# Thirteen unused matmuls of the identity on TensorE at the start of a decoder layer

### What does this kernel compute?

```python
def reference(x, ctx_768, W_qkv, W_out, Wq, bq, Wk, bk, Wv, bv, expert_sel, keys, values):
    x = _layernorm(x + attn(x, W_qkv, W_out))          # softmax(q k^T / 4 + window mask) v, then W_out
    x = _layernorm(x + xattn(x, ctx_768, Wq, bq, Wk, bk, Wv, bv))
    x = _layernorm(x + experts(x, expert_sel, keys, values))   # sigmoid gates, top 4 of 32
    return x
```

### What was edited?

Ten matmuls of the identity with itself are put between the wait on the identity and the first transposes, and three more between the wait on the query weights and the first queries' projection. They write columns 0 to 127 of `bank_s[1]`, which nothing reads before the first scores overwrite it.

```diff
             pe.wait_ge(ident_ready, 1)
+            for i in range(10):
+                pe.matmul(bank_s[1][:, 0:P], ident[:], ident[:], start=True, stop=True)
             front_xt(0)
             pe.wait_ge(wqkv_in[0], 16)
+            for i in range(3):
+                pe.matmul(bank_s[1][:, 0:P], ident[:], ident[:], start=True, stop=True)
             front_q(0)
             pe.wait_ge(wqkv_in[1], 16)
             front_k(0)
```

### Where does the old version spend its time?

How to read it: one execution, slowest core, us unless ns; L and a number is a source line. 1 busy time by engine, 2 the same in 40 slices (tenths; PEclk the granted TensorE clock), 3 DMA queues, 4 the chain that set the end, 5 groups by cost and what they waited for, 6 DMA issues and landing times.

```text
span 444.3 us, 12192 instructions
## 1 busy us (share of the span) xinstructions
PE 358.0 (81%) x3638; PEld 264.4 (60%) x3639; DVE 281.9 (63%) x824; ACT 239.0 (54%) x910; POOL 211.7 (48%) x242
## 2 busy tenths in 40 slices
PE   5789999999999999999888765989888898982000
PEld 3656866687777777777665432976555566650000
DVE  3335453477788787778877777776565565651596
ACT  2263764586786868778682222545454554540035
POOL 7222232132755737476574364677555565655000
PEclk9799999999999999999896965999999999997555
DMA  6411526026354363625461126465444555533994
GB/s 181 120 49 22 166 54 162 25 60 162 110 154 154 108 173 118 184 71 143 155 207 56 61 84 179 156 190 135 124 130 144 150 149 155 159 124 107 399 374 142
DMA packets 58800, 62.17 MB, mean 140 GB/s; under 512 B 16312, under 2 KB 51471, under 8 KB 58763
## 3 DMA queue, kind: packets, MB, share of 16 engines
q1 hardware_dynamic: 51851, 44.37, 35.6%
q0 software_dynamic: 6912, 17.35, 10.9%
HBM read 33.83 MB, written 25.26 MB: 133 GB/s over the span
## 4 chain that ended last, share of the span: by engine, by line
PE 38%; issue 17%; DVE 13%; POOL 12%; SPq 12%; DMA 4%; ACT 2%; POOLq 1%; ACTq 0%; DVEq 0%
SPq L466 9%; POOL pb L553 6%; POOL rows L564 6%; PE bank_m L1051 4%; PE bank_t L728 3%; PE bank_s L718 3%; PE bank_m L685 3%; PE bank_o L745 2%; PE bank_m L1030 2%; PE bank_m L694 2%; PE bank_s L989 2%; PE bank_t L1030 2%; DMA keys_sb<-parts 2%; SPq L311 1%; PE bank_m L677 1%
## 5 line engine op out<-in xcount | busy, mean ns | idle before, releaser
L553 POOL TENSOR_TENSOR pb<-pb,rs 128x512 f32<-128x512 f32 (+1 forms) x64 | 59.7, 933 | 112.9 <-DVE rs L1348 112.7
L1105 ACT ACTIVATE pb<-bank_s,mx 128x128 f32<-128x128 f32 (+1 forms) x256 | 87.0, 354 | 16.6 <-DVE mx L1341 15.9
L564 POOL DMA_INDIRECT rows<-xs,slot x56 | 55.5, 991 | 24.7 <-issue 13.9
L1114 ACT ACTIVATE pt<-bank_t 128x512 f32<-128x512 f32 (+1 forms) x64 | 38.4, 600 | 40.8 <-PE bank_t L728 40.6
L1105 ACT ACTIVATION_READ_ACCUMULATOR pb<-bank_s,mx 128x1 f32 x256 | 52.8, 206 | 0.0
L728 PE MATMUL bank_t<-ident,pb 128*128 128x128 f32 (+1 forms) x256 | 41.3, 285 | 6.3 <-POOL pb L553 4.5
L602 POOL DMA_INDIRECT parts<-qx,xs x34 | 33.4, 983 | 23.4 <-DVE qx L1723 15.0
L1341 DVE TENSOR_REDUCE mx<-bank_s 128x4 f32<-128x512 f32 (+1 forms) x64 | 38.7, 607 | 7.5 <-PE bank_s L718 7.5
L718 PE MATMUL bank_s<-kt,qx 64*128 64x128 f32 (+1 forms) x512 | 37.3, 283 | 1.5 <-DMA qx<-qt 1.4
L718 PEld LDWEIGHTS bank_s<-kt,qx 64*128 64x128 f32 x512 | 36.5, 200 | 2.6 <-DMA qx<-qt 1.9
L728 PEld LDWEIGHTS bank_t<-ident,pb 128*128 128x128 f32 (+1 forms) x256 | 27.9, 136 | 14.0 <-issue 5.9
(11 more groups left out here) (254 smaller groups left out, 877.8 us busy)
## 6 DMA issues: line engine op xcount, KB each, us to landing
rows<-pad_rows SPq DMA_DIRECT2D x8, 516.0 KB, 6.9
xs<-rows SPq DMA_DIRECT2D x64, 64.5 KB
keys_sb<-in_L_ffn_keys SPq DMA_DIRECT2D x16, 256.0 KB, 3.2
values_sb<-in_L_ffn_values SPq DMA_DIRECT2D x8, 512.0 KB, 5.8
keys_sb<-parts SPq DMA_DIRECT2D x8, 512.0 KB, 7.2
values_sb<-parts SPq DMA_DIRECT2D x8, 512.0 KB, 13.2
xg<-rows SPq DMA_DIRECT2D x32, 64.5 KB
wqkv_sb<-rows SPq DMA_DIRECT2D x32, 64.5 KB
```

The lines of the kernel that those rows point to most:

```text
L553: pool.tensor_tensor(out=p3, in0=p3, in1=rs[u][:].unsqueeze(2).broadcast_to([P, GP, kw]), op=ALU.mult)\
L564: pool.indirect_dma_start(rows_dram, bass.IndirectOffsetOnAxis(ap=slot_of(b)[:, n:n + 1], axis=0), xs_of(b)[:, t, k, :], None).then_inc(la ...
L1105: ins = act.activation(pb[u][:, f], bank_s[u][:, f], ACT.Exp, bias=mx[u][:, a:a + 1], accum_out=rsum[u][:, a:a + 1])
L1114: act.activation(pt[g % 2][0:kw, :], bank_t[0:kw, :], ACT.Copy).then_inc(pt_done, 1)
```

### What were the times without the change?

| what | value |
|---|---|
| time, median of 3 runs (lowest to highest) | 445.63 us (444.27 to 446.12) |
| the profiled execution: its own time, its span | 446.11 us, 444.3 us |
| TensorE busy | 358.0 us, 81% of the span |
| VectorE, ScalarE, GpSimd busy | 63%, 54%, 48% |
| mean granted clock of TensorE | 0.915 |
| issues of the eight transfers from qt to qx for sequence 0 | from 10.12 us, 5.28 us in all |
| issue of the three qkv weight transfers | from 1.28 us, median 4.9 us from issue to landing |

### What happened to the run time?

The edit hardly moved the run time (+0.43%).

The changed kernel takes 446.17 us (median of 20 runs, 443.97 to 452.38) and the kernel before 444.15 us (20 runs beside it, 441.77 to 449.56). The ratio is 1.0043, with a 95% interval of 1.0023 to 1.0062: slower by 0.43%, or 1.9 us. A gain of 1.6 us had been forecast, from 445.63 us, the median of three runs, which lies 1.5 us above that of the twenty.

The account below looks back on a forecast made before the run. The prediction put the queries' projection and the transfers to qx, a single chain at the start, on the path that sets the end. From a net gain of 1.4 to 1.8 us, 445.6 - 1.6 = 444.0 us, range 442.2 to 446.0.

Parts of the forecast that it names:

- The size of the ten matmuls: TensorE before the turns: ten extra matmuls take 1.4 to 2.2 us, from 1.6 to about 3.8 us, hardly holding the turns back.
- the gain promised to the ten: Queries' projection at the start: 1.78 us saved at full clock, net 1.4 to 1.8 us after possible delay by three matmuls.
- The clock: TensorE at the start: work from 1.6 us brings 2.4 GHz by about 5.1 us, cutting the queries' projection from 3.75 to 1.97.
- That a shift of the start passes on: From the queries' projection to the end: nearly all of the net 1.4 to 1.8 us passes on through earlier transfers to qx.
- The strongest other side: Start: query weights land late, clock stays low, three matmuls delay the projection, later 1.2 GHz stretches fall worse: 446.6 us.

### Why was the prediction wrong?

The forecast was a gain of 1.6 us; the kernel became 1.9 us slower, 446.17 us against 444.15 (ratio 1.0043, 1.0023 to 1.0062). Two steps failed: the added instructions were given no cost beyond their own place, and the ten matmuls were sized at half of what they took.

**Main cause: the number of added instructions, which was put at nothing.** The prediction counted the added matmuls as time and never as program length. The run that isolates it gave TensorE the same unused columns at the same two places in four wide matmuls instead of thirteen. The start was the same within 0.1 us, and the kernel took 443.90 us (ratio to the kernel before 0.9983, 0.9962 to 1.0005), where the thirteen, run again beside it, took 446.09 us (1.0031, 1.0003 to 1.0060). Thirteen matmuls of one column each in the same places, which hold nothing back, took 446.28 us (1.0044, 1.0013 to 1.0075). Thirteen such matmuls behind the start gave a ratio of 1.0024 (0.9991 to 1.0057), which does not decide.

**What the added instructions move.** A 16 KB packet of the instruction queue, taken for TensorE's instruction fetch, comes at 131.7 us in the kernel before, after the first scores of sequence 4, and at 127.7 us in the changed kernel. There it sits for 1.4 us on one DMA engine beside the last of the eight transfers that spread the queries to qx. This one takes 3.7 us to land, the scores wait 0.64 us for it in the middle, and GpSimd's next step is 1.05 us later. In four of four traces of kernels with thirteen added matmuls, wherever they stood and however long they were, these scores waited 0.64 to 1.17 us; in five of five with none, four, seven or ten they did not. At two other places it is the other way round. The first scores of sequence 3, near 104 us, waited 0.23 to 0.55 us in those five and in none of the four. The scores near 219 us took 1.87 to 1.92 us, with the granted clock down, in those five, and 1.05 to 1.40 us in the four.

**How much of the loss this explains: only in part.** Between GpSimd's step at 130.8 us of the kernel before and its first indirect transfer of the experts' part at 283.4 us, the changed kernel's trace lost 0.08 us net and that with the thirteen behind the start 0.2 us; the traces without the wait spread by as much. The other two of the four lost 3.6 and 3.7 us. In these the granted clock fell to half behind the wait, the values' projection took 3.07 and 3.31 us instead of 1.97, and by 147 us each was 2.7 us later. They are also executions that took 449.66 and 453.04 us, far above their kernels' medians, and how often the clock falls there was not counted. The executions nearest to the medians, that of the changed kernel at 446.44 us and that with four wide matmuls at 443.51 us, stand level at 283 us (282.96 and 282.98) and 2.9 us apart at the end. So that the program's length makes the loss is shown; through which waits it comes in an ordinary execution stays open, and these two traces put it behind 304 us, in the experts' part.

**The size of the ten matmuls: wrong by a factor of two.** They were sized by the four transposes, taken for eight: 1.4 to 2.2 us, done when x lands. A float32 matmul of 128 columns left two records, a transpose one: the ten took 4.4 us and held the turns (the transposes of sequence 0) from 3.78 to 6.00 us. This was the term that I would have called decisive. It explains a start without gain, the keys' projection starting at 10.36 us instead of 10.17, and not a slower kernel. With four matmuls in place of the ten the turns were not held back, the trace was 1.86 us ahead behind the first round, and the kernel took 442.89 us (ratio 0.9972, 0.9940 to 1.0003). That is 1.2 us under the kernel before by the ratio, the gain promised to the ten, though the interval just holds no change.

**The clock: right in substance.** The queries' projection did run at full speed, 1.97 us instead of 3.75. The full clock had been expected by 5.1 us, and the turns, which began at 6.00 us and took 0.84 us (1.09 in full at the low clock), still ran partly slow; since the projection had been moved to 7.62 us, this cost nothing. The Trainium skill, page "TensorE: Matmul & The Clock Gate", Part 1, says that the throttled state is the default and that activity releases it; these traces agree, the first work of every one of them running at half rate.

**That a shift of the start passes on: right as far as the runs tell.** With the turns held to 6.24 us by a wait alone, the kernel took 446.58 us, 2.1 us more (0.8 to 3.4), for a shift of 1.76 us behind the first round, of which 1.3 us were left at 283 us. The changed kernel was 0.4 us ahead behind the first round, although its keys' projection had started 0.19 us later, because the granted clock fell at another point. Three executions with this start were ahead by 0.33 to 0.42 us, all against a single execution of the kernel before.

**The strongest other side: the time was near, 446.6 us, and the way was not.** It was to come from late query weights and a clock kept low. In the changed kernel the three matmuls ran at 6.67 us, well behind those weights, and ended before xt was there; they held nothing. That the time was near is luck.

### What carries over to other kernels?

Adding instructions to an engine can move its later instruction fetches against the transfers of the whole kernel; here thirteen matmuls did, and ten or fewer hardly. When a change makes a kernel slower far behind its place, look for the instruction queue's packets in both traces beside the transfer that lands late, and test with the same work in fewer, wider instructions. Do not stop at the first late step: follow the offset between the traces to the end, since a later stretch can give it back, as the one at 219 us did. Fill an idle stretch by the duration of the very operation used: here four float32 matmuls fitted the wait for x and the trace came out 1.86 us ahead, and ten overran it by 2.2 us.

### What did the runs show of the hardware?

- A float32 matmul by a 128x128 weight takes 0.44 us for 128 columns at the low clock (ten in 4.4 us), and 1,280 columns take the same 4.4 us in three matmuls: here the cost went by columns. Four transposes of 128 columns took 1.09 us in all at that clock.
- A 16 KB instruction packet took 1.4 us of one DMA engine, and while it and what stood behind it were worked off, the DMA share of all sixteen was 0.16 for 1.5 us although two transfers were out. That the last transfer to qx waited on that very engine is inferred from this; the traces do not name the engine.
- Near 131 us, a wait of TensorE of 1.02 and 1.17 us was followed by a fall of the clock to 0.50 in two traces; waits of 0.64 and 0.74 us at the same place were not. The projection behind it took 1.1 and 1.3 us longer, about as much as the wait. The length of the last wait does not decide alone: near 218 us TensorE waited 1.22 to 1.23 us in all nine traces, and the sixteen scores behind it took 1.87 to 1.92 us in five, 1.05 to 1.06 in three and 1.40 in one.
- In the first microseconds the granted clock reads 1.00 in the windows while durations are those of 1.2 GHz (3.75 us against 1.97 for the same projection); there, go by durations. With the queries' projection starting at 5.55 to 5.64 us in three executions, the clock was up before the keys' projection in one (1.97 us) and not in two (3.75 us).
